# Norm scalings, clamps and maxima splits of VectorE in other instruction forms

## The diff under test

VectorE's layer-norm scalings, the clamps of squared norms and of hyperbolic maxima, and the splits of maxima are written with other instructions. A `tensor_scalar` becomes a `scalar_tensor_tensor`; a copy that rounds to bf16 becomes a reduction over one value; and a subtraction of a bf16 part becomes a subtraction of an f32 copy of that part, which an added reduction makes. `ORDER` is the same. The diff also lets `rotary` and `part` be placed on either engine, but all are placed on VectorE, as before, and the warm-up operand now shares the memory of `yn`.

```diff
     "ht": [0, 0, 0, 0, 1, 1, 1, 0],
+    "rotary": [0, 0, 0, 0, 0, 0, 0, 0],
+    "part": [0, 0, 0, 0],
...
+        nscale = sb("nscale", [P, 2])
...
+        mpart = sb("mpart", [P, N_STD, NB])
...
             def norm_apply(x, m, src, dst):
                 e.wait_ge(ln_rstd[x], m + 1)
                 for n in range(LN_BLOCKS[x][1]):
-                    nc.vector.tensor_scalar(dst(n), src(n), mv[x][:, n, 0:1], rstd[x][:, n:n + 1],
-                                            ALU.subtract, ALU.mult).then_inc(ln_out[x], 1)
+                    nc.vector.scalar_tensor_tensor(dst(n), src(n), mv[x][:, n, 0:1], rstd[x][:, n:n + 1].broadcast_to([P, C]),
+                                                   ALU.subtract, ALU.mult).then_inc(ln_out[x], 1)
...
-                    nc.vector.tensor_scalar(n4[:, :, 0, 0:N_NORM], n4[:, :, 0, 0:N_NORM], NORM_MIN2, 1.0 / HD, ALU.max, ALU.mult)
-                    nc.vector.tensor_scalar(n4[:, :, 1, 0:N_NORM], n4[:, :, 1, 0:N_NORM], NORM_MIN2, None, ALU.max)
+                    for s in range(2):
+                        heads = n4[:, :, s, 0:N_NORM]
+                        nc.vector.scalar_tensor_tensor(heads, heads, NORM_MIN2, nscale[:, s:s + 1].unsqueeze(2)
+                                                       .broadcast_to([P, HB, N_NORM]), ALU.max, ALU.mult)
...
-                    nc.vector.tensor_scalar(hm[:, c, 1], hm[:, c, 0], ARG_MIN, None, ALU.max).then_inc(hm_step, 1)
+                    nc.vector.scalar_tensor_tensor(hm[:, c, 1], hm[:, c, 0], ARG_MIN, hm[:, c, 0], ALU.max, ALU.max).then_inc(hm_step, 1)
...
-                    nc.vector.tensor_copy(parts[0], hm[:, c, 3]).then_inc(hm_part, 1)
-                    e.wait_ge(hm_part, 3 * c + 1)
-                    nc.vector.tensor_tensor(hm[:, c, 4], hm[:, c, 3], parts[0], ALU.subtract).then_inc(hm_part, 1)
-                    e.wait_ge(hm_part, 3 * c + 2)
-                    nc.vector.tensor_copy(parts[1], hm[:, c, 4]).then_inc(hm_part, 1)
-                    e.wait_ge(hm_part, 3 * c + 3)
-                    nc.vector.tensor_tensor(parts[2], hm[:, c, 4], parts[1], ALU.subtract).then_inc(hsp_ready, 1)
+                    whole, rest_h, part_h = (hm[:, c, n] for n in (3, 4, 0))
+                    same = lambda v: v.unsqueeze(3)
+                    nc.vector.tensor_reduce(parts[0], same(whole), AX.X, ALU.max).then_inc(hm_part, 1)
+                    e.wait_ge(hm_part, 5 * c + 1)
+                    nc.vector.tensor_reduce(part_h, same(parts[0]), AX.X, ALU.max).then_inc(hm_part, 1)
+                    e.wait_ge(hm_part, 5 * c + 2)
+                    nc.vector.scalar_tensor_tensor(rest_h, whole, 1.0, part_h, ALU.mult, ALU.subtract).then_inc(hm_part, 1)
+                    e.wait_ge(hm_part, 5 * c + 3)
+                    nc.vector.tensor_reduce(parts[1], same(rest_h), AX.X, ALU.max).then_inc(hm_part, 1)
+                    e.wait_ge(hm_part, 5 * c + 4)
+                    nc.vector.tensor_reduce(part_h, same(parts[1]), AX.X, ALU.max).then_inc(hm_part, 1)
+                    e.wait_ge(hm_part, 5 * c + 5)
+                    nc.vector.scalar_tensor_tensor(parts[2], rest_h, 1.0, part_h, ALU.mult, ALU.subtract).then_inc(hsp_ready, 1)
...
                     nc.vector.tensor_reduce(mm[:, h, t], both, AX.X, ALU.max).then_inc(m_step[i], 1)
                     nc.vector.tensor_reduce(parts[0], both, AX.X, ALU.max, negate=True).then_inc(m_step[i], 1)
-                    e.wait_ge(m_step[i], 4 * c + 2)
-                    nc.vector.scalar_tensor_tensor(mres[:, h, t], mm[:, h, t], -1.0, parts[0], ALU.mult,
+                    same = lambda v: v.unsqueeze(3)
+                    e.wait_ge(m_step[i], 6 * c + 2)
+                    nc.vector.tensor_reduce(mpart[:, h, t], same(parts[0]), AX.X, ALU.max).then_inc(m_step[i], 1)
+                    e.wait_ge(m_step[i], 6 * c + 3)
+                    nc.vector.scalar_tensor_tensor(mres[:, h, t], mm[:, h, t], -1.0, mpart[:, h, t], ALU.mult,
                                                    ALU.subtract).then_inc(m_step[i], 1)
-                    e.wait_ge(m_step[i], 4 * c + 3)
-                    nc.vector.tensor_reduce(parts[1], mres[:, h, t].unsqueeze(3), AX.X, ALU.max).then_inc(m_step[i], 1)
-                    e.wait_ge(m_step[i], 4 * c + 4)
-                    nc.vector.tensor_tensor(parts[2], mres[:, h, t], parts[1], ALU.subtract).then_inc(msp_ready[i], 1)
+                    e.wait_ge(m_step[i], 6 * c + 4)
+                    nc.vector.tensor_reduce(parts[1], same(mres[:, h, t]), AX.X, ALU.max).then_inc(m_step[i], 1)
+                    e.wait_ge(m_step[i], 6 * c + 5)
+                    nc.vector.tensor_reduce(mpart[:, h, t], same(parts[1]), AX.X, ALU.max).then_inc(m_step[i], 1)
+                    e.wait_ge(m_step[i], 6 * c + 6)
+                    nc.vector.scalar_tensor_tensor(parts[2], mres[:, h, t], 1.0, mpart[:, h, t], ALU.mult,
+                                                   ALU.subtract).then_inc(msp_ready[i], 1)
...
-            nc.gpsimd.memset(warm[:, :].bitcast(F32), 0.0).then_inc(warm_set, 1)
+            nc.gpsimd.memset(yn[:, 0:HALF // (2 * C), :], 0.0).then_inc(warm_set, 1)
```

More of the change, by code:

```diff
@@ L229 @@
 PLACES = {"rstd": ("pool", "scalar"), "square": ("pool", "vector", "scalar"), "add_root": ("pool", "vector"),
-          "distance": ("pool", "vector", "scalar"), "shift": ("pool", "vector"), "ht": ("scalar", "vector")}
+          "distance": ("pool", "vector", "scalar"), "shift": ("pool", "vector"), "ht": ("scalar", "vector"),
+          "rotary": ("vector", "pool"), "part": ("vector", "pool")}
 WHERE = {what: [PLACES[what][v] for v in where] for what, where in CHOICE.items()}
@@ L322, in build @@
         unused = sb("unused", [P, NSTEP * N_HYP])
-        warm = sb("warm", [P, HALF], BF16)
         mhalf = sb("mhalf", [P, HB])
@@ L366, in build @@
         yn = sb("yn", [P, NB, C])
+        warm = yn[:, :, :].rearrange("p n c -> p (n c)")[:, 0:HALF // 2].bitcast(BF16)
         spare = Rt[:, RR - 2, :, :].rearrange("p h t -> p (h t)")
@@ L432, in build @@
         rotq_ready = sem("rotq_ready")
+        raw_ready = sem("raw_ready")
+        turned = sem("turned")
         sq_ready = sem("sq_ready")
@@ L445, in build @@
         part0_ready = sem("part0_ready")
-        part1_ready = sem("part1_ready")
-        parts_ready = sem("parts_ready")
+        part1_ready = [[sem(f"part1_ready{a}_{i}") for i in range(2)] for a in range(2)]
+        parts_ready = [[sem(f"parts_ready{a}_{i}") for i in range(2)] for a in range(2)]
         m_step = [sem(f"m_step{i}") for i in range(2)]
@@ L549, in shift, with rotary, last_part, rotary_before @@
                                  ).then_inc(sub_done[place("shift", k)], 1)
+        def rotary(engine, tb, q):
+            b = tb % 2
+            K2 = HD // 2
+            c4, s4, n4 = (t[:, tb, :].unsqueeze(1).unsqueeze(3) for t in trig)
+            pairs = q.rearrange("p (s x k h) -> p s x k h", s=2, x=2, k=K2)
+            r2 = rot2[:, b, :].rearrange("p (s x k h) -> p s x k h", s=2, x=2, k=K2)
+            engine.tensor_tensor(rot1[:, b, :].rearrange("p (s k h) -> p s k h", s=4, k=K2),
+                                 q.rearrange("p (s k h) -> p s k h", s=4, k=K2),
+                                 c4.broadcast_to([P, 4, K2, H]), ALU.mult)
+            engine.tensor_tensor(r2[:, :, 0], pairs[:, :, 1], s4.broadcast_to([P, 2, K2, H]), ALU.mult)
+            return engine.tensor_tensor(r2[:, :, 1], pairs[:, :, 0], n4.broadcast_to([P, 2, K2, H]), ALU.mult)
+        def last_part(engine, u):
+            _, a, i = u
+            engine.wait_ge(part1_ready[a][i], 1)
+            engine.nop(nofuse=True)
+            engine.tensor_tensor(sp[:, a, 2, :], rest[:, a, :], sp[:, a, 1, :], ALU.subtract).then_inc(parts_ready[a][i], 1)
+        def rotary_before(tb, where):
+            return sum(place("rotary", n) == where for n in range(tb))
         def tile(k):
@@ L678, in _ @@
                     _, a, i = u
-                    held(e, parts_ready, 2 * i + a + 1)
+                    held(e, parts_ready[a][i], 1)
                     e.dma_start((q_parts, k_parts)[a][i].rearrange("m r t -> r m t"), sp[:, a, :, :]
@@ L976, in stage @@
                     e.wait_ge(v_ones, 1)
-                    e.wait_ge(rot_ready, u[1] + 1)
+                    if place("rotary", u[1]) == "vector":
+                        e.wait_ge(rot_ready, rotary_before(u[1] + 1, "vector"))
+                    else:
+                        computed(e, u)
+                        nc.scalar.activation(qk[:, u[1], :], misc(u)[:, 0:2 * QW], ACT.Identity).then_inc(raw_ready, 1)
                     nc.scalar.activation(V[:, u[1], 0:H * VW].rearrange("p (h e) -> p h e", e=VW)[:, :, 0:HD],
@@ L1003, in stage @@
                     evacuated(e, ("split", a, i))
-                    nc.scalar.activation(sp[:, a, 1, :], rest[:, a, :], ACT.Identity).then_inc(part1_ready, 1)
```

(22 more changed lines are left out.)

## The program it belongs to

```python
x = x + layernorm(attn(layernorm(x)))      # 16 heads of 8 channels
x = x + layernorm(ffn(layernorm(x)))       # 128 -> 512 -> 128, ternary weights

# attn: rotary on q and k, then three kinds of heads
outs.append(_sdpa(q[:, :N1], k[:, :N1], v[:, :N1], 1.0 / math.sqrt(HD)))          # 6 heads
outs.append(_hyp_attn(q[:, N1:N1 + N2], k[:, N1:N1 + N2], v[:, N1:N1 + N2], curvature))  # 4 heads
qn = q[:, N1 + N2:] / jnp.maximum(jnp.linalg.norm(q[:, N1 + N2:], axis=-1, keepdims=True), 1e-12)
kn = k[:, N1 + N2:] / jnp.maximum(jnp.linalg.norm(k[:, N1 + N2:], axis=-1, keepdims=True), 1e-12)
outs.append(_sdpa(qn, kn, v[:, N1 + N2:], math.sqrt(HD)))                          # 6 heads

# _hyp_attn: dis = sqrt(1/curv) * arccosh(max(-curv * inner, 1 + 1e-7)); scores = 1 / (eps + dis)
```

## Where the time went without the edit

| | |
|---|---|
| time, median of 3 runs | 242.72 us (241.61 to 242.74) |
| profiled execution, its own time | 242.32 us |
| its span on the slowest core | 240.5 us (cores: 236.9 to 240.5) |
| busy: PE / VectorE / ScalarE / GpSimd | 75% / 78% / 82% / 62% |
| chain of waits: VectorE / TensorE / ScalarE / issue / GpSimd | 42% / 29% / 13% / 7% / 7% |
| on that chain: maxima L1248, norm scalings L1108 | 12%, 2% |

### Its profile

One profiled execution on the slowest core, in us unless ns is written; L12 is line 12 of the kernel. 1 busy time (PEld: TensorE's weight loads), 2 busy tenths in 40 slices (PEclk: granted clock), 3 DMA queues, 4 the chain that ended last, 5 costly groups with the idle time before them and its releaser, 6 DMA issues.

```text
span 240.5 us, 3861 instructions; the slowest of 8 cores (236.9 to 240.5 us)
## 1 busy us (share of the span) xinstructions
PE 180.3 (75%) x1147; PEld 82.6 (34%) x1162; DVE 186.6 (78%) x467; ACT 196.3 (82%) x222; POOL 149.6 (62%) x130
## 2 busy tenths in 40 slices
PE   8727628598778887788778677897759779985982
PEld 3306304244333332232333214222225232742671
DVE  2589999999976678977999888889776765248825
ACT  2949848589897898998989999999887999993552
POOL 8892451998498759896351549971794269684011
PEclk9985976989988999999999955999997999998597
DMA  5850525242005100000000000000000000000101
GB/s 105 220 12 5 129 59 149 94 124 78 33 24 139 37 0 3 0 0 3 2 0 3 3 0 1 3 0 0 3 0 3 0 3 0 3 1 0 44 0 48
DMA packets 6086, 7.99 MB, mean 33 GB/s; under 512 B 810, under 2 KB 5106, under 8 KB 5778
## 3 DMA queue, kind: packets, MB, share of 16 engines
q1 hardware_dynamic: 6066, 7.73, 12.8%
HBM read 5.56 MB, written 2.10 MB: 32 GB/s over the span
## 4 chain that ended last, share of the span: by engine, by line
DVE 42%; PE 29%; ACT 13%; issue 7%; POOL 7%; DMA 1%; DVEq 0%; POOLq 0%; ACTq 0%
DVE mx L1248 12%; PE psO L751 9%; PE psS L738 5%; PE psM L800 4%; DVE Rt L1133 4%; POOL Rt L548 3%; DVE Ut L1126 3%; DVE early L1126 3%; ACT Pt L914 3%; ACT Rt L922 2%; PE psM L720 2%; DVE xn L1108 2%; PE psM L769 2%; ACT Rt L926 2%; DMA x<-x 1%
## 5 line engine op out<-in xcount | busy, mean ns | idle before, releaser
L1248 DVE TENSOR_REDUCE mx<-psM 128x1 f32<-128x512 f32 (+3 forms) x96 | 59.4, 653 | 10.5 <-PE psM L804 5.5
L914 ACT ACTIVATE Pt<-psS 128x1024 f32<-128x1024 f32 (+2 forms) x60 | 54.2, 936 | 8.7 <-PE psS L741 6.6
L800 PE MATMUL psM<-KA,QA 128*128 128x512 bf16 (+3 forms) x114 | 35.0, 348 | 16.9 <-DVE mx L1248 6.6
L504 POOL TENSOR_TENSOR Rt<-Rt,Ut 128x2048 f32<-128x2048 f32 (+1 forms) x6 | 22.9, 3814 | 26.3 <-ACT Rt L926 26.3
L738 PE MATMUL psS<-QA,KA 128*128 128x512 bf16 (+3 forms) x138 | 35.9, 339 | 3.5 <-ACT Pt L914 2.4
L548 POOL TENSOR_TENSOR Rt<-Rt,mB 128x2048 f32<-128x2048 f32 (+3 forms) x10 | 33.5, 3348 | 7.2 <-ACT Rt L949 3.4
L751 PE MATMUL psO<-Pt,V 128*32 128x512 f32 (+3 forms) x288 | 30.3, 517 | 0.9 <-ACT Pt L914 0.5
L541 POOL TENSOR_SCALAR Rt<-Rt,rcv 128x512 f32<-128x512 f32 (+3 forms) x40 | 24.6, 616 | 9.4 <-ACT Rt L930 6.7
L800 PEld LDWEIGHTS psM<-KA,QA 128*128 128x128 bf16 x120 | 10.9, 100 | 44.0 <-DVE mx L1248 20.2
L504 POOL TENSOR_TENSOR Rt<-Rt,early 128x1536 f32<-128x1536 f32 (+2 forms) x6 | 18.6, 3094 | 8.5 <-ACT Rt L926 8.5
L738 PEld LDWEIGHTS psS<-QA,KA 128*128 128x128 bf16 x144 | 13.1, 101 | 21.8 <-issue 10.8
(11 more groups left out here) (168 smaller groups left out, 357.2 us busy)
## 6 DMA issues: line engine op xcount, KB each, us to landing
QA<-q_parts SPq DMA_DIRECT2D x6, 192.0 KB
KA<-k_parts SPq DMA_DIRECT2D x6, 192.0 KB
q_parts<-sp SPq DMA_DIRECT2D x2, 384.0 KB, 3.7
k_parts<-sp SPq DMA_DIRECT2D x2, 384.0 KB, 4.2
QA<-q_parts SPq DMA_DIRECT2D x6, 96.0 KB
KA<-k_parts SPq DMA_DIRECT2D x6, 96.0 KB
x<-x SPq DMA_DIRECT2D x2, 256.0 KB, 5.1
w_sb<-w SPq DMA_DIRECT2D x2, 256.0 KB, 7.1
```

The costliest lines, as they stand in the source:

```text
L504: engine.tensor_tensor(tile(k), tile(k), Ut[k % 2][:, :, 0:span(k)[1]], ALU.add).then_inc(pass_done_by, 1)
L800: last = nc.tensor.matmul(o[:, s - s0, :], queries(s, P * tb, P), KA[:, kh, s, 0:kn], start=s == s0, stop=not diag, skip_group_check=True)
L914: nc.scalar.activation(Pt[:, n % PR, hr[0]:hr[1], 0:w], scores_of(i, hr[1] - hr[0], w), ACT.Exp).then_inc(s_free[i % 2], 1)
L1248: nc.vector.tensor_reduce(mx[:, kh, i0:i0 + ns, tb], misc(u)[:, 0:ns * kn].rearrange("p (s k) -> p s k", s=ns), AX.X, ALU.max if s0 < N_ST ...
```

## Expected

The prediction took four engines handing tiles to each other to bound the kernel between 30 and 215 us. Its terms, -1.8 - 0.3 + 1.4, made -0.7 us: 242.0 us, 8 times in 10 between 239.9 and 244.0.

## Measured

New time over old: 1.0315, so slower.

The changed kernel takes 250.16 us where the kernel before takes 242.58 us: ratio 1.0315, 95% interval 1.0277 to 1.0352. It is slower, by about 7.5 us. In some executions, of the kernel before and of the changed one alike, the cores of one half of the chip (cores 0 to 3, or 4 to 7) show a lower clock and the time is some per cent longer, 262.21 us in one of the changed kernel, and the ratios leave those out.

The account below looks back on a forecast made before the run.

Parts of the forecast that it names:

- The new forms do not wait: Splits and clamp of maxima: rewritten steps escape waits for GpSimd, about 2.4 us less on VectorE, near 1.8 on the path.
- the residue step: Split of maxima, ending at 177.72 us: 1.27 us against 0.18 elsewhere, so about 1.1 us is a wait for GpSimd.
- the other side: Strongest opposing case: two-tensor forms wait for GpSimd as well, only the additions remain, time about 244.1 us.
- The reduction between them did not wait: Reduction between the waiting steps of before: it did not wait for GpSimd, taken as a sign for the new forms.
- The norms give 25 ns each: Layer norms at the end: some 14 scalings on the closing chain may each give 25 ns, 0.3 us.
- Twelve added reductions, 3.1 us of VectorE, 1.4 us on the path: Six splits, two reductions each, about 0.22 us plus 0.04 us until the next: a cost, perhaps 1.4 us on the path.

## Review

### Why the prediction was wrong

The forecast was 242.0 us, with 239.9 to 244.0 as range; measured were 250.16 us. The main cause of the measured outcome: two subtractions in the first split of the hyperbolic maxima, 0.18 and 0.23 us of work, took 2.36 and 0.77 us, because the added reductions moved them from just ahead of a 2.35 us addition on GpSimd to just behind its start. With GpSimd's addition held until that split was complete, and every new form kept, the kernel took 245.36 us, 0.8% above the kernel before instead of 3.15%.

- **"The new forms do not wait": wrong, and the step that failed.** The prediction had read rightly that two steps of before waited for GpSimd, and then took the new forms to be free of it. The clamp of the hyperbolic maxima took 1.12 us as a `tensor_scalar` and 1.11 us as a `scalar_tensor_tensor`; the residue step at the end took 1.27 us before and 1.04 after. The waits stayed, shorter only by as much as the step started later. With the two subtractions written as `tensor_tensor` they took 2.37 and 0.77 us. The row to stop at was the residue step of before: it was a two-operand step, already a `scalar_tensor_tensor`, and had waited. The prediction used that in its sentence on the other side, and not in its sum, which took 1.8 us off for waits that stayed and put nothing in for new ones. The new ones came to 2.72 us in the first hyperbolic split alone.
- **"The reduction between them did not wait": right.** One-operand reductions of 0.22 and 0.18 us ran in the middle of GpSimd's additions. This doesn't hold for every step with one operand: with the hyperbolic split put back to its old form, its copy to bf16 took 2.39 to 2.40 us on four of eight cores, beginning 0.01 to 0.02 us behind a GpSimd addition.
- **"The norms give 25 ns each": wrong.** 340 ns before and 344 after in eight of the closing scalings, 335 and 340 in the other sixteen. The 292 ns came from a step without a per-partition scalar. Only the first norm gained, whose eight scalings the prediction also took at 340 ns and which had a mean of 464: one had taken 0.745 us beside a fill (`memset`) of GpSimd's, which reads nothing, and in the new form none of them took over 0.351 us.
- **"Twelve added reductions, 3.1 us of VectorE, 1.4 us on the path": near in length, wrong in kind.** A split grew by 0.38 to 0.46 us where 0.52 was put in. The reductions were priced by their own length; their price is where they move the next step that GpSimd can hold up. With only this one split in its new form (0.46 us longer in each of its two places) the kernel took 248.96 us, 2.3% above before.
- **The other side (the two-operand forms wait as well, 244.1 us): right mechanism, far too small.** It counted waits that stay, not new ones, nor what follows a wait. TensorE idled 3.94 us for the split where it had idled 0.36. On the slowest core of the changed kernel 10.2 us between 60 and 100 us then ran at 1.2 GHz, against 3.4 us before. With the split put back to its old form and the rest new, the kernel was as slow, 251.3 us: cores that waited 2.24 us and kept 2.4 GHz spanned 242.4 and 243.1 us, one with the same wait and 17.1 us at 1.2 GHz spanned 249.1.

Shown: the collision, its independence of the form for these subtractions, and three quarters of the loss. Supported: the part of the lower clock in it. With 17 matmuls in TensorE's idle time the lower clock of that stretch vanished on seven of eight cores, and the stretch from the copy of the transposed hyperbolic maxima to a row of ten maxima near 100 us took 31.15 or 31.16 us there, against 32.09 to 34.16 in the changed kernel. The time of that kernel, 2.25% above before (0.6 to 3.9%), is too loose to price it. Open: the remaining 0.8%. The other added reductions are in it. So is the clock of later stretches: with the addition held, the two slowest cores (244.1 and 244.2 us) ran 20.5 us at 1.2 GHz between 100 and 200 us, its other cores (239.6 to 242.3 us) 10.2 to 13.7, and those of the kernel before 6.8 to 13.7; what brought this on is not known. In the changed kernel that sum is 13.7 us on the slowest core, as before, so it doesn't explain why the delay there grew from 5.6 us at the row of ten maxima to 7.5 us at the end.

### What to carry to other kernels

When VectorE and GpSimd both work from SBUF, look at what GpSimd is running at the start of every short step of VectorE on the path, two-operand steps first: a 0.2 us step can cost the whole of GpSimd's instruction, and 0.15 us of slack can be all that keeps it out. Price an added instruction by the collisions it moves, not by its length. If a short chain matters, let GpSimd's long instruction wait for it: a wait more, on an engine that in the changed kernel idled 5.6 us a little later, won back most of the loss. If a step must run beside GpSimd, a one-value `tensor_reduce` can (0.22 us inside an addition). A single operand is not enough: a `tensor_copy` to bf16 took 2.40 us and a `tensor_scalar` 1.12 us in such a place.

### What the runs showed of the hardware

- A VectorE step with two SBUF operands waited, in the splits, to the end of the GpSimd addition that had begun before it, by as little as 0.01 us (64.98 against 64.97 us), in each of `tensor_tensor` f32, `tensor_tensor` with a bf16 operand and `scalar_tensor_tensor` (2.37, 2.24, 2.36 us for 0.2 us of work). The Trainium skill, SBUF — State Buffer, "Who interferes with whom", says that such an instruction "contends with a GpSimd instruction that reads SBUF", and that the first to issue holds the shared ports for its whole length. In the splits the traces agree with both; the case near 51 us below, where GpSimd was first and paid, does not bear out the second.
- The same section says that a `tensor_reduce` never contends on trn2, and that two-input steps don't contend with a GpSimd instruction that only writes. By these rules too the traces agree: 0.22 us inside an addition, and the norm scaling at no more than 0.351 us beside a fill.
- A VectorE step with one SBUF operand can wait as well: a `tensor_copy` from f32 to bf16 (128x16) took 2.39 to 2.40 us on four cores, 0.01 to 0.02 us behind a 2.35 us addition, and 0.20 us elsewhere.
- Which of the two pays can turn on 0.05 us. A GpSimd `tensor_scalar` (128x512, 2.00 us alone) and a VectorE two-operand subtraction met near 51 us. Where GpSimd had begun 0.02 to 0.07 us first (two cores before, two after), it took 2.51 to 2.55 us and VectorE 0.68 to 0.70. Where it had begun 0.11 to 0.15 us first (one core before, two after), it took 2.00 or 2.01 us and VectorE 1.08 to 1.12. In neither case did VectorE wait for GpSimd's end, as it did in the splits, and why is not known.
- One and the same program with the same wait of 2.23 to 2.24 us gave cores from 242.4 to 249.1 us. The stretch behind the wait took 31.15 us with none of it at 1.2 GHz, 33.18 with 6.8 us and 37.07 with 17.1 us.
